# A graph network's last edge pass: index rows compared in 16 bits, and VectorE's operations interleaved

**Profile.** How to read it: one execution, slowest core, us unless ns; L and a number is a source line. 1 busy time by engine, 2 the same in 40 slices (tenths; PEclk the granted TensorE clock), 3 DMA queues, 4 the chain that set the end, 5 groups by cost and what they waited for, 6 DMA issues and landing times. The chain is left out here.

```text
span 9989.5 us, 202595 instructions
## 1 busy us (share of the span) xinstructions
PE 6448.2 (65%) x43513; PEld 4536.5 (45%) x43514; DVE 6630.9 (66%) x18340; ACT 3220.4 (32%) x10775; POOL 5093.1 (51%) x4618
## 2 busy tenths in 40 slices
PE   5667644777851577777777776023265788888884
PEld 2444432555541366666666665010132444444443
DVE  4777753666643588888888887345442777777775
ACT  1000011100000255555555554010011566666663
POOL 2777761777762255655655554000120566666662
PEclk6888875666565588888888887555555899999997
DMA  2555552444446133333333333045513799999996
GB/s 67 151 151 153 152 158 68 115 115 115 114 117 71 47 82 81 84 83 83 84 84 83 83 82 81 26 145 159 135 21 122 152 167 167 167 167 167 167 167 163
DMA packets 1146106, 1148.60 MB, mean 115 GB/s; under 512 B 289249, under 2 KB 1033276, under 8 KB 1145670
## 3 DMA queue, kind: packets, MB, share of 16 engines
q0 software_dynamic: 306480, 560.26, 28.3%
q1 hardware_dynamic: 587094, 463.37, 16.5%
q10 hardware_dynamic: 252480, 124.41, 4.6%
HBM read 681.64 MB, written 469.01 MB: 115 GB/s over the span
## 5 line engine op out<-in xcount | busy, mean ns | idle before, releaser
L912 POOL DMA_INDIRECT agg<-L3p_msg,L3p_idx x832 | 1316.8, 1583 | 778.7 <-ACT L3p_msg L1026 589.7
L1386 POOL DMA_INDIRECT msg_Gs<-table_s,msg_mi x808 | 814.5, 1008 | 1147.4 <-DMA msg_y<-direction 961.9
L550 POOL DMA_INDIRECT L1u_G<-table_short,L1u_mi x912 | 898.2, 985 | 433.4 <-issue 254.1
L550 POOL DMA_INDIRECT L0u_G<-table_short,L0u_mi x912 | 901.9, 989 | 423.0 <-issue 238.9
L1387 POOL DMA_INDIRECT msg_Gd<-table_d,msg_mi x808 | 833.4, 1031 | 273.5 <-issue 273.5
L1662 PE MATMUL psum<-msg_wl,msg_RT 128*128 128x128 f32 (+1 forms) x4848 | 873.1, 329 | 57.2 <-ACT msg_RT L1563 52.6
L1079 PE MATMUL psum<-L3p_prod,L3p_S 128*128 128x480 f32 x1664 | 776.1, 590 | 160.8 <-ACT L3p_prod L1019 160.4
L1662 PEld LDWEIGHTS psum<-msg_wl,msg_RT 128*128 128x128 f32 (+1 forms) x4848 | 808.8, 242 | 120.3 <-ACT msg_RT L1563 92.2
L1019 ACT ACTIVATE L3p_prod<-L3p_prod,pair_y 128x64 f32<-128x64 f32 x2496 | 638.5, 336 | 468.3 <-DVE L3p_prod L962 466.9
L1637 PE MATMUL psum<-ident,msg_xn 128*128 128x128 f32 x808 | 233.2, 386 | 584.7 <-DVE msg_xn L1422 580.4
L1651 PE MATMUL psum<-ident,msg_R 128*128 128x128 f32 (+1 forms) x2424 | 508.3, 328 | 74.4 <-DVE msg_R L1480 69.2
(11 more groups left out here) (486 smaller groups left out, 16362.7 us busy)
## 6 DMA issues: line engine op xcount, KB each, us to landing
L3p_row<-in_rows SPq DMA_DIRECT2D x832, 128.0 KB
partial<-L0u_acc SPq DMA_DIRECT2D x228, 320.0 KB
values<-msg_V ACTq DMA_DIRECT2D x202, 320.0 KB
partial_count<-L1u_acc SPq DMA_DIRECT2D x228, 226.0 KB
att_V<-values ACTq DMA_DIRECT2D x456, 80.0 KB, 2.3
att_V<-values SPq DMA_DIRECT2D x456, 80.0 KB, 2.3
L3p_at<-in_tile SPq DMA_DIRECT2D x832, 32.0 KB
msg_at<-in_attr SPq DMA_DIRECT2D x202, 130.0 KB
```

The lines of the kernel that those rows point to most:

```text
L550: pool.indirect_dma_start(G[m][:, j, :], None, table, bass.IndirectOffsetOnAxis(mi[m][:, j:j + 1], 0)).then_inc(gathered[m], 16)
L912: pool.indirect_dma_start(agg[t], bass.IndirectOffsetOnAxis(idx[b][:, t:t + 1], 0), msg[t][:, :], None, compute_op=ALU.add).then_inc(added ...
L1386: pool.indirect_dma_start(Gs[b][:, t, :], None, table_s, bass.IndirectOffsetOnAxis(mi[b][:, t:t + 1], 0)).then_inc(gathered[b], 16)
```

**Old kernel.**

- time, median of 3 (lowest to highest): 9983.62 us (9974.56 to 10001.74)
- the profiled execution: time, span: 9991.28 us, 9989.5 us
- whole span, busy: TensorE, VectorE, ScalarE, GpSimd: 6448.2, 6630.9, 3220.4, 5093.1 us
- granted TensorE clock over the span: 0.756 of full
- first group's products start, in the trace: 7784.15 us

**Computes.**

```python
# s: 64 scalars, v: 32 vectors of each node, after a linear map
rhat = edge_attr / jnp.linalg.norm(edge_attr, axis=-1, keepdims=True)
sh1 = SQRT3 * rhat
w = jax.nn.relu(edge_feature @ W_fc1) @ W_fc2
w0, w1, w2, w3, w4 = jnp.split(w, [64, 128, 160, 192], axis=-1)
xs, xv = s[dst], v[dst]
out0a = w0 * xs
out0b = w3 * (jnp.einsum('emi,ei->em', xv, sh1) * INV_SQRT3)
out1a = (w1 * xs)[:, :, None] * sh1[:, None, :]
out1b = w2[:, :, None] * xv
out1c = w4[:, :, None] * (jnp.cross(xv, sh1[:, None, :]) * INV_SQRT2)
tp = jnp.concatenate([out0a, out0b, out1a..., out1b..., out1c...], axis=-1)   # 480 columns
agg = jax.ops.segment_sum(tp, src, num_segments=N) / DENOM
```

**Modification.** The source and destination rows are loaded once, converted to 16-bit integers by VectorE and stored to a buffer in HBM, from which the pass then loads; the node numbers they are compared with are kept in 16 bits too. The outputs of the comparisons stay float32. In the pass VectorE's operations of one group are put in another order, and a wait for an earlier result (`c.mark` gives it) stands in front of the operation that needs it. `t1` and `t2` are joined by `t3` and `t4`; the masked count of repeated sources leaves `same`: it is done in the group that uses it, no longer at the end of the group before.

```diff
-        row = [sb(f"row{b}", [P, TG, 2 * P], I32) for b in range(2)]
+        row = [sb(f"row{b}", [P, TG, 2 * P], I16) for b in range(2)]
...
-                        sp.dma_start(row[b][:, j, :], D["rows2"][bass.ds(t, 1), :].partition_broadcast(P)).then_inc(row_in[b], 16)
+                        sp.dma_start(row[b][:, j, :], rows16[bass.ds(t, 1), :].partition_broadcast(P)).then_inc(row_in[b], 16)
...
# pair_tables, ahead of the pass
+                sp.dma_start(wide[:, :], bass.AP(D["rows2"].tensor, 0, [[n, P], [1, n]])).then_inc(s["wide_in"], 16)
+                sp.wait_ge(s["wide_in"], 32)
+                sp.dma_start(bass.AP(rows16.tensor, 0, [[n, P], [1, n]]), narrow[:, :]).then_inc(s["narrow_out"], 16)
+                sp.wait_ge(s["narrow_out"], 16)
...
+                dve.wait_ge(s["wide_in"], 16)
+                c.link(nc.vector.tensor_copy(narrow[:, :], wide[:, :]))
+                dve.sem_inc(s["wide_in"], 16)
...
# VectorE, one group
-                    prepare(c, g, b)
+                    dve.wait_ge(s["x_ready"], tile(g, TG))
+                    scalars(g, b, 0)
+                    dotted = c.mark(nc.vector.tensor_tensor(three(t1[:, :, :]), three(v[:, :, 0:96]), direction(1), ALU.mult))
+                    crossed = c.mark(nc.vector.tensor_tensor(three(t2[:, :, :]), three(v[:, :, NV:4 * NV]), direction(3), ALU.mult))
+                    dotted()
+                    two_added = c.mark(nc.vector.tensor_tensor(t3[:, :, :], t1[:, :, 0:NV], t1[:, :, NV:2 * NV], ALU.add))
                     if more:
-                        select(c, g + 1, ni, nb)
-                    products(g, b, 0)
-                    index(c, g, b)
-                    products(g, b, 1)
+                        select(g + 1, ni, nb)
+                    two_added()
+                    dot_ready = c.mark(nc.vector.tensor_tensor(Q[b][:, :, D0:B0], t3[:, :, :], t1[:, :, 2 * NV:3 * NV], ALU.add))
+                    turned = c.mark(nc.vector.tensor_tensor(three(t4[:, :, :]), three(v[:, :, 2 * NV:5 * NV]), direction(2), ALU.mult))
+                    scalars(g, b, 1)
+                    turned()
+                    dve.sem_inc(s["turned_out"], 1)
+                    crossed()
+                    cross_ready = c.mark(nc.vector.tensor_tensor(Q[b][:, :, X0:MSG], t2[:, :, :], t4[:, :, :], ALU.subtract))
+                    dve.wait_ge(s["s_ready"], g + 1)
+                    masked = c.mark(nc.vector.tensor_tensor(junk[:, :, :], Sk[b][:, :, :], T["lower"][:, :].unsqueeze(1).to_broadcast([P, TG, P]), ALU.mult))
+                    dot_ready()
+                    cross_ready()
+                    vectors(b, 0)
+                    masked()
+                    counted = c.mark(nc.vector.reduce_sum(rep[:, :], junk[:, :, :], AX.X))
                     if more:
 
                         dve.wait_ge(s["agg_ready"], tile(g, 0))
-                        same(c, g + 1, nb)
+                        same(g + 1, nb)
+                    counted()
+                    shifted = c.mark(nc.vector.scalar_tensor_tensor(off[:, :], rep[:, :], 0.5, T["pair_spare"][:, bass.ds(g * TG, TG)], ALU.is_gt, ALU.mult))
+                    if more:
+                        dve.wait_ge(s["s_ready"], g + 2)
+                        dve.sem_inc(row_free[nb], 1)
+                    dve.wait_ge(s["msg_ready"], tile(g, 0))
+                    shifted()
+                    nc.vector.tensor_tensor(idx[b][:, :], off[:, :], T["pair_key"][:, bass.ds(g * TG, TG)], ALU.add).then_inc(s["idx_ready"], 1)
+                    vectors(b, 1)
```

More of the change, by code:

```diff
@@ L7 @@
 I32 = mybir.dt.int32
+I16 = mybir.dt.int16
 ALU = mybir.AluOpType
@@ L724, in __init__, with pair_tables @@
         assert self.count // 2 <= 512
-def pair_tables(nc, T, D, S, V):
+def pair_tables(nc, T, D, S, V, rows16):
     half = V.count // 2
-    names = ["loaded", "made", "dve_step", "placed", "counted", "u_ready", "turn_ready", "turned", "ids_ready", "field_ready", "field_out", "squared", "root_ready"]
+    names = ["wide_in", "narrow_out", "loaded", "made", "dve_step", "placed", "counted", "u_ready", "turn_ready", "turned", "ids_ready", "field_ready", "field_out", "squared", "root_ready"]
     with phase(nc, names) as s, ExitStack() as st:
@@ L744, in pair_tables @@
         FIELD = [T["bank"][4], T["bank"][5]]
+        n = S.tiles * 2 * P // P
+        wide, narrow = sb("wide", [P, n], I32), sb("narrow", [P, n], I16)
         key, ymul = T["pair_key"], T["pair_y"]
@@ L834, in pair_tables, with pair_pass @@
         T["few_in_count"] += 16 * V.chunks
-def pair_pass(nc, T, D, S, V, L, attrT, wA_dram, wB_dram, table, agg):
+def pair_pass(nc, T, D, S, V, rows16, L, attrT, wA_dram, wB_dram, table, agg):
     K2, H2 = wA_dram.shape
@@ L850, in pair_pass @@
     names = ["w_loaded", "x_loaded", "at_in0", "at_in1", "row_in0", "row_in1", "row_free0", "row_free1", "st_ready", "s_ready", "x_ready", "turned_out", "copied", "b_ready",
-             "hid_ready", "hid_done", "w_ready", "first_step", "dve_step", "u_ready", "p_ready", "agg_ready", "msg_ready", "idx_ready"]
+             "hid_ready", "hid_done", "w_ready", "dve_step", "u_ready", "p_ready", "agg_ready", "msg_ready", "idx_ready"]
     with phase(nc, names) as s, ExitStack() as st:
@@ L859, in pair_pass @@
         at = [sb(f"at{b}", [K2, HE]) for b in range(2)]
-        row = [sb(f"row{b}", [P, TG, 2 * P], I32) for b in range(2)]
+        row = [sb(f"row{b}", [P, TG, 2 * P], I16) for b in range(2)]
         Q = [sb(f"Q{b}", [P, TG, MSG]) for b in range(2)]
-        t1, t2 = sb("t1", [P, TG, 3 * NV]), sb("t2", [P, TG, 3 * NV])
+        t1, t2, t3, t4 = sb("t1", [P, TG, 3 * NV]), sb("t2", [P, TG, 3 * NV]), sb("t3", [P, TG, NV]), sb("t4", [P, TG, 3 * NV])
         hidT = [sb(f"hidT{b}", [H2, HE]) for b in range(2)]
         rep, junk = sb("rep", [P, TG]), sb("junk", [P, TG, P])
-        off = [sb(f"off{b}", [P, TG]) for b in range(2)]
+        off = sb("off", [P, TG])
         idx = [sb(f"idx{b}", [P, TG], I32) for b in range(2)]
@@ L875, in pair_pass @@
         last = V.doubles - 1
-        steps = 5 + 1 + 4 + 1
+        steps = 9
         def tile(g, t):
@@ L923, in three, with select @@
                     return x.rearrange("p t (k c) -> p t k c", c=NV)
-                def select(c, g, i, b):
+                def select(g, i, b):
                     dve.wait_ge(row_in[b], 16 * TG * i + 16 * TG)
-                    c.link(nc.vector.tensor_tensor(ST[b][:, :, :], row[b][:, :, P:2 * P],
-                                                   T["pair_id"][:, bass.ds(g * TG, TG)].unsqueeze(2).to_broadcast([P, TG, P]), ALU.is_equal))
-                    dve.sem_inc(s["st_ready"], 1)
@@ L932, in same @@
[L932 to L940, removed]
@@ L942, in prepare @@
-                def prepare(c, g, b):
-                    dve.wait_ge(s["x_ready"], tile(g, TG))
-                    dve.wait_ge(s["copied"], g + 1)
[L946 to L956, removed]
@@ L958, in products, with same @@
-                def products(g, b, h):
-                    dve.wait_ge(s["w_ready"], tile(g, 2 * h + 2))
+                    nc.vector.tensor_tensor(ST[b][:, :, :], row[b][:, :, P:2 * P],
+                                            T["pair_id"][:, bass.ds(g * TG, TG)].unsqueeze(2).to_broadcast([P, TG, P]), ALU.is_equal).then_inc(s["st_ready"], 1)
+                def same(g, b):
+                    nc.vector.tensor_tensor(Sk[b][:, :, :], row[b][:, :, 0:P],
+                                            T["pair_key_i"][:, bass.ds(g * TG, TG)].unsqueeze(2).to_broadcast([P, TG, P]), ALU.is_equal).then_inc(s["s_ready"], 1)
@@ new lines, in scalars @@
+                def scalars(g, b, h):
+                    dve.wait_ge(s["w_ready"], tile(g, 2 * h + 2))
+                    dve.wait_ge(s["copied"], g + 1)
+                    two = slice(2 * h, 2 * h + 2)
+                    nc.vector.tensor_tensor(prod[:, two, 0:2 * NS].rearrange("p t (k c) -> p t k c", c=NS), W4[:, two, 0:2 * NS].rearrange("p t (k c) -> p t k c", c=NS),
+                                            Q[b][:, two, A0:D0].unsqueeze(2).to_broadcast([P, 2, 2, NS]), ALU.mult).then_inc(s["u_ready"], 1)
@@ L960, in products, with vectors @@
+                def vectors(b, h):
                     two = slice(2 * h, 2 * h + 2)
                     w, q, p = W4[:, two, 0:W], Q[b][:, two, :], prod[:, two, :]
-                    nc.vector.tensor_tensor(p[:, :, 0:2 * NS].rearrange("p t (k c) -> p t k c", c=NS), w[:, :, 0:2 * NS].rearrange("p t (k c) -> p t k c", c=NS),
-                                            q[:, :, A0:D0].unsqueeze(2).to_broadcast([P, 2, 2, NS]), ALU.mult).then_inc(s["u_ready"], 1)
                     nc.vector.tensor_tensor(p[:, :, NS + D0:NS + B0], w[:, :, 2 * NS:2 * NS + NV], q[:, :, D0:B0], ALU.mult)
@@ L969, in products @@
                     ins.then_inc(s["p_ready"], 1)
[L971 to L975, removed]
                 def group(c, i, b, more=True):
```

(35 more changed lines are left out.)

**Outcome.** Change in run time: -1.2%.

The changed kernel takes 9868.03 us, median of 4 runs (9836.31 to 9874.71); its ratio to the kernel before (four runs, median 9979.09 us), taken over all runs and not from the medians, is 0.9878, 95% interval 0.9856 to 0.9901. The profiled execution has a span of 9862.9 us, 126.6 us less than before. Nearly all of it comes from the pass: from its first scatter to its last, 207.75 groups apart, it took 2028.7 us before (7795.11 to 9823.82 us) and 1906.3 us after (7789.89 to 9696.14 us), so a group went from 9.765 to 9.176 us, 0.59 us less (9.76 and 9.18 us in what follows).

What follows compares the result with a forecast made beforehand. The prediction took VectorE's dependent operations to bound the pass before and TensorE after: 8.06 + 0.80, about 8.9 us per group. Saving 0.86 us on 208 groups, some 180 us, gave 9810 us, between 9730 and 9895 us.

Steps and rivals of the forecast that it cites:

- forecast saving: In the L3 edge pass, 0.86 us less per group on 208 groups, some 180 us.
- VectorE's chain of dependent operations bounded the pass before: L3 edge pass: a 9.76 us group closes through VectorE; a dependent operation follows after 0.70 us, an independent one after 0.48.
- VectorE alone would need 7.8 us per group: VectorE, per group: eight or nine of eleven gaps closed at 0.22 us each, about 1.9 us, leaving some 7.8 us.
- The 16-bit comparison itself gains nothing: VectorE's comparison in 16 bits: no gain expected, since its output stays float32; the gain is on the DMA side.
- The smaller rows take 0 to 1.0 us off the DMA engines' 8.9 us per group: Loads' queue, 2.6 us per group: halved rows save between nothing and 1.0 us; DMA floor 7.9 to 8.9 us.
- time by bytes: Loads' queue: if DMA time goes by bytes, halved rows save 1.0 us per group; if by packets, nothing.
- The conversion costs nothing that matters: Conversion of the rows ahead of the pass: lies under waits and costs at most a few us.
- TensorE then sets the pace: TensorE, per group: 8.06 us work plus 0.80 us wait for ScalarE's spread, about 8.9 us; its wait for VectorE's selection goes.

**Why the prediction had the cause right and one term too small.**

The prediction was 9810 us (9730 to 9895 us); 9868 us lies in the range, with about two thirds of the forecast saving: 0.59 us per group instead of 0.86 us. The main cause of the measured gain is VectorE's new order: alone, with the rows still in 32 bits, it took the kernel to 0.9908 of the time before (0.989 to 0.9926) and a group of four tiles from 9.76 to 9.35 us; with the smaller rows it is 9.18 us. The order takes VectorE's waits for its own results away, and VectorE's own time was the length of a group: it waited only 0.03 us per group for other engines.

- **VectorE's chain of dependent operations bounded the pass before.** Right. A 384-element operation that the next one waited for kept VectorE for 0.70 us from start to start; with an independent one behind it, it is 0.46 to 0.47 us in the changed kernel. The Trainium skill, VectorE: DVE Perf Modes, section The DRAIN you can't avoid, says that between chained operations the semaphore costs nothing extra (measured on eight copies) and that the pipeline's emptying is paid either way, but also that an operation that is not held starts earlier. This trace does not agree with the first, with 0.24 us more where the next operation waited, and the measurement decides; it agrees with the last. The new order also puts the selection, for which TensorE had waited 0.9 us per group, earlier. That alone could not have shortened a group in which VectorE had no time to spare, but it was not run by itself. With the rows in 16 bits and the old order the DMA share fell from 0.91 to 0.85 and the time did not move (ratio 1.0003), so it was not the DMA engines.
- **VectorE alone would need 7.8 us per group, with eight or nine of eleven waits closed at 0.22 us each.** It needs less: 9.18 us less its 1.85 us of waiting is 7.3 us. Ten waits were closed, by 0.12 to 0.34 us each (mean start to start, 8300 to 9100 us of both traces), 2.4 us in all instead of 1.9 us. VectorE no longer bounds, so this miss did not show in the time.
- **The 16-bit comparison itself gains nothing.** Right: 692 ns for the 512 elements both in the kernel before and with the smaller rows alone; in the new order it is 682 ns with rows of 16 bits and 685 ns with rows of 32. The Trainium skill, VectorE: DVE Perf Modes, section What auto-detection actually checks, wants every tensor in 16 bits for two elements a cycle; the output here is float32, and the trace agrees.
- **The smaller rows take 0 to 1.0 us off the DMA engines' 8.9 us per group.** Right, near the end of time by bytes: the loads' queue went from 2.6 to 1.74 us. The scatters' share took part of it back, 6.3 to 6.65 us.
- **The conversion costs nothing that matters.** Right: its 1.00 us on VectorE lies ahead of a wait of 6.76 us for TensorE, and the pass's first products start at 7781.07 us, where they started at 7784.15 us before. With the smaller rows alone, conversion included, the time was 1.0003 of that before.
- **TensorE then sets the pace, with 8.06 us of work and an unchanged wait of 0.80 us for ScalarE's spread, 8.9 us in all.** This is the term that was too small. TensorE's work was 8.0 us as forecast, but it waited 1.12 us: 0.87 us for the spread, 0.11 us for VectorE's products, 0.14 us ahead of the next rows (8.0 + 1.12 is 9.1 us, measured 9.18 us). (The 0.80 us itself was 0.78 us, as the stretch it was read from holds 156 groups and not 153.)

  The reason given for that wait, ScalarE's program order, does not hold by itself. In front of the spread stand two copies of sums out of PSUM, and these wait for earlier scatters to land, 0.41 us per group before and 0.73 us after. With the spread moved ahead of the copies, ScalarE's wait for landings rose to 2.45 us and TensorE's waits stayed at 1.12 us in all; the group became 0.16 us shorter, and that is TensorE's work, 7.88 us at a granted clock of 1.00 instead of 8.03 us at 0.98. With scatters of half the columns (the other half of the sums left out) and ScalarE's order unchanged, TensorE's waits fell to 0.57 us, that for the spread from 0.87 to 0.42 us, and the group became 0.69 us shorter, 0.16 us of it again work at a clock of 1.00. With both, TensorE waits 0.27 us and a group takes 8.11 us: the order counts once the copies no longer wait. The prediction had the scatters' landings in no term, though the DMA engines' 8.9 us per group was as near to the 8.9 us of its sum as could be.

Of the forecast 0.86 us, then, 0.27 us did not come: TensorE waits 0.32 us per group more than the 0.80 us of the sum, 0.07 us for the spread and 0.25 us in two waits that the sum did not have. Scatters of half the columns take away 0.55 us of its 1.12 us of waits; how much of the 0.32 us is theirs is not shown. The smaller rows are worth nothing while VectorE is the bound. Behind the new order they bring about 0.3% (0.9908 to 0.9878, with intervals that overlap a little), 0.18 us per group in these traces (9.35 to 9.18 us): 0.11 us of it are waits of TensorE, 0.08 us its work, at a granted clock of 0.98 instead of 0.96.

The saving is a matter of the pass: TensorE's granted clock was 0.96 of full in the pass before and 0.98 after, both near the upper level (2.4 GHz), and its work per group changed by less than 0.1 us, so the clock has little part in the 0.59 us. In the smaller differences between the kernels it has one, as said.

What stays open: why a scatter's landing takes as long as it does. Scatters of half the columns take most of that weight from the pass, but they also write to other addresses, a region half as large, and the two were not told apart; whether fewer and larger scatters, or more message buffers, would do the same was not tried.

**What to carry to other kernels.**

A wait between two dependent operations of one engine is paid each time, 0.12 to 0.34 us on VectorE here, even when the engine appears to be busy most of the time (0.80 of it here); an independent operation put between them takes it away. When such a change makes one engine faster, look at every resource that was nearly full before (here the DMA engines, at 0.91) and ask which waits grow as the period shrinks: a remedy that is worth nothing alone (the smaller rows) can be worth something behind it (some 0.3% here). And a wait for an engine is not a matter of that engine's order until what it waited for itself has been followed one step further. When a kernel becomes shorter, take TensorE's work and its waits apart: with the spread moved, the waits had only changed their name.

**What the runs showed of the hardware that was not expected.**

The time that a scatter's packets take isn't theirs alone. Per packet (the queue's share times 16 engines times 1200 us, over its packets from 8300 to 9500 us) it was 175 ns before (64.5%, 70653 packets), 181 ns with the smaller rows and the old order, and 185 ns in the changed kernel, at the same bytes per packet: what the loads give up, the scatters partly take. With half the bytes a scatter's packet still took 119 ns (50.7%, 81499 packets), about 65% of 185 ns. The loads' packets went from 46 to 31 ns when their mean size went from 732 to 439 bytes. And a DMA share of 0.92 in the profile of the changed kernel was not full: with the new order and the rows in 32 bits it was 0.95.
